# Splitting the attention operands into two fp16 parts instead of three, with the width of a head moved from the operands into the scale of the exponential

## The chip, the cores and the metric

The kernel runs on one core of a Trainium2 chip. The metric is the device time of one execution in microseconds (us), as the median of several executions. Engines are named as in the profile: PE is TensorE's matmul, PEld its weight load, DVE is VectorE, ACT is ScalarE, POOL is GpSimd, SP is the engine that issues the DMAs.

## The reference

The input x is 4 x 2048 tokens of 256 channels. Four residual layers follow each other; each normalises its input, computes, normalises the result and adds it. Only the first, an attention with 16 heads of 16 channels, is touched by the change:

```python
x = inputs.reshape(B, T, NUM_HEADS, HEAD_DIM).transpose(0, 2, 1, 3)
q = x * rotation_params[None, :, None, :]
k = x * entangle_params[None, :, None, :]
v = x
attn_scores = jnp.einsum('bhid,bhjd->bhij', q, k) * scale      # scale = 1 / sqrt(16)
attn_weights = jax.nn.softmax(attn_scores, axis=-1)
out = jnp.einsum('bhij,bhjd->bhid', attn_weights, v)
```

So a score is the sum over the 16 channels of a head of x_i * (rotation * entangle / 4) * x_j. The other three layers (a gated feed-forward, a linear attention with its own feed-forward, a feed-forward with integer weights) run afterwards in the function `later_layers`, which the change leaves as it is.

## The kernel before

`softmax_attention` runs first. x lies in SBUF as `xs`, 128 tokens on the partitions. The 4 x 16 = 64 heads (NHD) are taken in 8 groups of 8 (a group is 128 channels of one batch). For each group the tokens must lie along the free axis and the channels on the partitions, and fp32 values must be cut into fp16 parts so that the matmuls can take fp16 and still come out nearly as in fp32. That is `split_round`, four rounds of 512 tokens for a group: DVE copies to `staged`, PE turns four 128x128 blocks into the PSUM bank `TURN` (`turn_round`), DVE multiplies once by `q_factor` and once by `k_factor` (columns with the root of |rotation * entangle / 4| and its signed counterpart) into `qk`, and cuts each into a high part, the same high part scaled down, and a low part (`parts`, 2 x 3 parts). SP stores `parts` in DRAM (`split_dram`, `store_round`) and loads for each head a `qT` and a `kT` tile (`load_operands`: eight DMAs for a head, since both tiles hold their 64 rows twice, `COPIES`). The parts are placed so that one matmul over 64 rows gives high*high + low*high + high*low; two of the 64 rows (`BIAS`) are for a bias that only heads with large scores use.

A head has 16 blocks of 128 keys. For one block j and one half of the 2048 queries, `half_scores` makes 128x1024 scores in two PSUM banks (two matmuls); ACT takes the exponential of the 1024 columns in one instruction into `probs`; when both halves are done PE multiplies `probs` with `vals` (values and a column of ones) into `ACC`. There are 3 score slots in PSUM (`SLOTS`), 4 `probs` buffers, and PE works 3 blocks ahead (`AHEAD`). ACT has 64 x 32 = 2048 such exponentials in a row, with one immediate scale:

```python
nc.scalar.activation(probs[:, j % PROBS, half * T // 2:(half + 1) * T // 2], SCORES[slot_of(at)], ACT.Exp,
                     scale=OPERAND_SCALE ** -2).then_inc(exps_done, 1)
```

At the end of a head `finish` copies the sums, PE turns them and DVE divides. The rounds of the next group are spread over the first four heads of a group: PE turns one at j == 4 (`ROUND_AT`) and waits at j == 8 (`GENERAL_AT`) until DVE has read it (`round_read`).

Before the first head there is a start that nothing overlaps: DVE clears tiles and makes the factors (`rot_col`, `width`, `root`; POOL raises `width` to the power -0.5 as `inverse_root`), normalises the first batch (`norm`), does four rounds of group 0, SP stores them, waits for the stores and loads the operands of head 0; the weights of the later layers (three DMAs) are issued right behind these loads.

An activation in the later layers reads a bias from a column of SBUF, `hT` with `bias=W["b1"][:, 0, i:i + 1]` (128x512, Gelu, line 1006). The others, such as `gate` with `scale=DEQUANT / NORM_SCALE` (128x512, Silu, line 1033) and the copy `gated` (128x512, line 1041), have immediates only.

Of the kernel before, what the change touches and what calls it, by code (L numbers as in the profile page):

```python
# [7 lines left out]
AX = mybir.AxisListType  # L8
# [19 lines left out]
PARTS = 3  # L28
STRIP = 64
PARTS_MAX = 2  # L30
# [3 lines left out]
OPERAND_SCALE, LOW_SCALE, MAX_SCALE = 2.0 ** 2, 2.0 ** 11, 2.0 ** 15  # L34
# [61 lines left out]
def softmax_attention(nc, x_in, rot, ent, floats, ints, rows, weight_mem, row_mem, narrow, ident, heads_out):  # L96

    with ExitStack() as ctx:
# [8 lines left out]
        width, root, inverse_root = sb("width", [P, KC]), sb("root", [P, KC]), sb("inverse_root", [P, KC])  # L107
        rot_col, ent_col = sb("rot_col", [P, KC]), sb("ent_col", [P, KC])
        q_factor, k_factor = sb("q_factor", [P, KC]), sb("k_factor", [P, KC])
# [7 lines left out]
        qk = sb("qk", [P, 2, BANK])  # L117
# [20 lines left out]
        pool_init, consts, setup_step, root_ready = sem("pool_init"), sem("consts"), sem("setup_step"), sem("root_ready")  # L138
# [15 lines left out]
        SPLIT_STEPS = 3  # L154
        LOADS = len(COPIES) * 4 * 16
        WIDTH_READY = 1 + 4 * len(COPIES) + 2 + 3
# [4 lines left out]
        def _(sp):  # L161
            for dst, src in ((rot_row, rot), (ent_row, ent)):
                sp.dma_start(dst[:, :], src.rearrange("h d -> (h d)").partition_broadcast(P)).then_inc(rot_loaded, 16)

            for dst, src in ((rot_col, rot), (ent_col, ent)):
                for half in range(KC):
                    sp.dma_start(dst[:, half:half + 1], src[half * GH:(half + 1) * GH, :].rearrange("h d -> (h d)").unsqueeze(1)).then_inc(rot_loaded, 16)
# [9 lines left out]
            def load_operands(head, group, e):  # L177
# [9 lines left out]
                for at in COPIES:  # L187
                    sp.dma_start(qT[buf][at:at + 2 * D, :], src[0:2]).then_inc(qk_loaded[buf], 16)
                    sp.dma_start(qT[buf][at + LAST:at + LAST + D, :], src[2:PARTS]).then_inc(qk_loaded[buf], 16)
                    sp.dma_start(kT[buf][at:at + 2 * D, :], src[PARTS:PARTS + 2]).then_inc(qk_loaded[buf], 16)  # L190
                    sp.dma_start(kT[buf][at + LAST:at + LAST + D, :], src[PARTS + 2:2 * PARTS]).then_inc(qk_loaded[buf], 16)
# [36 lines left out]
        def _(pool):  # L228
# [16 lines left out]
            pool.wait_ge(setup_step, WIDTH_READY)  # L245
            pool.tensor_tensor(inverse_root[:, :], width[:, :], neghalf[:, 0:KC], ALU.pow).then_inc(root_ready, 1)
# [11 lines left out]
        def _(pe):  # L258
# [53 lines left out]

            for r in range(ROUNDS):
                if r > 0:
                    pe.wait_ge(round_read, r)
                turn_round(0, r)
# [52 lines left out]
        def _(act):  # L369
            for group in range(GROUPS):  # L370
                for at in range(GH * HALVES):
                    j, half = at // 2, at % 2
                    if half == 0:
# [3 lines left out]
                                         scale=OPERAND_SCALE ** -2).then_inc(exps_done, 1)  # L377

        @block.vector
        def _(dve):  # L380
# [9 lines left out]
            dve.wait_ge(rot_loaded, 16 * (2 + 2 * KC))  # L390
            setup.link(V.scalar_tensor_tensor(rot_col[:, :], rot_col[:, :], D ** -0.5, ent_col[:, :], ALU.mult, ALU.mult))
            setup.link(V.scalar_tensor_tensor(width[:, :], rot_col[:, :], -1.0, rot_col[:, :], ALU.mult, ALU.max))
            setup.link(V.tensor_scalar(width[:, :], width[:, :], TINY, None, ALU.max))
            assert setup.n == WIDTH_READY
            setup.done(V.scalar_tensor_tensor(rot_row[:, :], rot_row[:, :], D ** -0.5, ent_row[:, :], ALU.mult, ALU.mult))
            for t in vals:
                setup.done(V.memset(t[:, :, D:D + 1], 1.0))
            for at in COPIES:
                for t in kT:
                    setup.done(V.memset(t[at + BIAS:at + BIAS + PARTS_MAX, :], MAX_SCALE))  # L400
            dve.wait_ge(root_ready, 1)
            setup.done(V.reciprocal(root[:, :], inverse_root[:, :]))
# [59 lines left out]
            def prepare(head, group, e):  # L462
# [4 lines left out]
                for at in COPIES:  # L467
                    ins = V.memset(qT[buf][at + BIAS:at + BIAS + PARTS_MAX, :], 0.0)  # L468
# [892 lines left out]
```

## Time and profile before

| | |
|---|---|
| time, median of 3 runs | 3490.91 us (3488.72 to 3494.63) |
| the profiled execution | 3494.63 us, its span 3492.8 us |
| attention, from the first exponential to the last | 87.3 to about 1968 us of the span |
| busy ACT over the span | 2364.9 us (68%) |
| busy PE / DVE / POOL over the span | 3005.0 / 1536.6 / 215.5 us |
| DMA | 177.75 MB |

How to read it: the span is the time from the first to the last instruction of one execution taken by the hardware profiler. The kernel has two stages with different limits, attention up to about 1968 us and the later layers, so a share of the whole span says little; it is the stretch that counts. The granted TensorE clock is given as a share of full speed.

### The profile page before, as it was taken

How to read it: one execution, taken by the hardware profiler on the slowest of the kernel's cores; microseconds unless marked ns; L12 is line 12 of the kernel's file. 1: busy time of each engine (PE TensorE's matmuls, PEld its weight loads, DVE VectorE, ACT ScalarE, POOL GpSimd, SP SyncE). 2: the span in 40 equal slices, each digit the busy share in tenths (PEclk: the TensorE clock that was granted, in tenths of full speed). 3: DMA queues.
4: the chain of work that ended last, by engine and by line, in shares of the span. 5: the costliest groups of instructions: out<-in, count | busy, mean ns of one | idle time of the engine just before them, and what ended most of it. 6: DMA issues, size and time to landing. Idle time of an engine off the chain costs nothing. (4 is left out here: it accounts for less than half of the span.)

```text
span 3492.8 us, 48331 instructions
## 1 busy us (share of the span) xinstructions
PE 3005.0 (86%) x18048; PEld 1233.5 (35%) x18048; DVE 1536.6 (44%) x3537; ACT 2364.9 (68%) x2627; POOL 215.5 (6%) x184
## 2 busy tenths in 40 slices
PE   0999999999999999999999666579888888889996
PEld 0222222222222222222122244456666666656564
DVE  6234222312212223123121266656777777766664
ACT  0999999999999999999999622123333333333322
POOL 0000000000000000000000011101111111110110
PEclk9999999999999999999999878789999999999998
DMA  6211111111111111011011112111221111111010
GB/s 192 87 42 42 60 33 51 51 33 60 42 40 57 37 42 60 33 51 51 33 33 33 28 54 73 55 49 49 63 63 56 54 54 54 42 43 55 24 43 19
DMA packets 124719, 177.75 MB, mean 51 GB/s; under 512 B 41936, under 2 KB 99536, under 8 KB 124240
## 3 DMA queue, kind: packets, MB, share of 16 engines
q1 hardware_dynamic: 124496, 174.76, 15.7%
q8 instruction: 142, 2.33, 0.3%
q14 instruction: 81, 0.66, 0.1%
HBM read 107.62 MB, written 67.11 MB: 50 GB/s over the span
## 5 line engine op out<-in xcount | busy, mean ns | idle before, releaser
L376 ACT ACTIVATE probs<-ps 128x1024 f32<-128x1024 f32 x2048 | 1879.0, 1302 | 2.0 <-PE ps L278 1.8
L336 PE MATMUL ps<-probs,vals 128*32 128x512 f32 x8192 | 1091.4, 605 | 0.0
L278 PE MATMUL ps<-qT,kT 64*128 64x512 f16 x4096 | 756.9, 386 | 143.3 <-DMA kT<-split_dram 27.6
L278 PEld LDWEIGHTS ps<-qT,kT 64*128 64x128 f16 x4096 | 186.6, 93 | 1223.9 <-ACT probs L376 1133.4
L508 DVE COPY sums<-ps 128x512 f32<-128x512 f32 x64 | 44.3, 692 | 1125.7 <-PE ps L336 1125.7
L336 PEld LDWEIGHTS ps<-probs,vals 128*32 128x32 f32 x8192 | 161.4, 108 | 257.6 <-issue 244.2
L773 PE MATMUL layers_ps<-weight_mem,hT 128*128 128x256 f32 x1024 | 233.8, 388 | 0.0
L767 PE MATMUL layers_ps<-yT,weight_mem 128*128 128x512 f32 x512 | 227.8, 597 | 2.8 <-ACT hT L1006 2.8
L1033 ACT ACTIVATE gate<-layers_ps 128x512 f32<-128x512 f32 x96 | 57.3, 597 | 243.2 <-PE layers_ps L921 198.0
L773 PEld LDWEIGHTS layers_ps<-weight_mem,hT 128*128 128x128 f32 x1024 | 199.8, 197 | 29.3
L921 PE MATMUL layers_ps<-n4T,weight_mem 128*128 128x512 f16 x768 | 178.1, 388 | 31.4 <-DVE n4T L1256 23.4
L1006 ACT ACTIVATE hT<-layers_ps,weight_mem 128x512 f32<-128x512 f32 x128 | 87.2, 687 | 112.7 <-PE layers_ps L767 112.5
L773 PE MATMUL layers_ps<-weight_mem,uT 128*128 128x256 f32 x512 | 124.4, 404 | 14.8 <-DVE x L1213 11.3
L767 PEld LDWEIGHTS layers_ps<-yT,weight_mem 128*128 128x128 f32 x512 | 95.0, 191 | 116.1 <-issue 104.4
L468 DVE MEMSET qT<- 2x1024 uint32 x128 | 116.7, 912 | 36.4 <-issue 24.6
L1041 ACT ACTIVATE gated<-gate 128x512 f16<-128x512 f32 x96 | 59.5, 627 | 94.6 <-DVE gate L1266 94.5
L434 DVE TENSOR_SCALAR qk<-ps,q_factor 128x512 f32<-128x512 f32 x32 | 24.0, 751 | 225.6 <-PE ps L269 225.6
L921 PEld LDWEIGHTS layers_ps<-n4T,weight_mem 128*128 128x128 f16 x768 | 75.3, 100 | 126.4 <-issue 21.8
L773 PEld LDWEIGHTS layers_ps<-weight_mem,uT 128*128 128x128 f32 x512 | 104.4, 205 | 32.2 <-issue 11.5
L985 ACT ACTIVATE v_ones<-layers_ps 128x1024 f32<-128x1024 f32 x16 | 16.4, 1027 | 140.6 <-PE layers_ps L773 140.6
L739 POOL TENSOR_TENSOR rstd_x<-ve_x,neghalf_k 128x4 f32<-128x4 f32 x64 | 70.3, 1098 | 634.7 <-DVE ve_x L1088 634.7
L773 PE MATMUL layers_ps<-weight_mem,k_act 128*128 128x256 f32 x256 | 69.7, 433 | 35.2 <-ACT k_act L975 35.2
(157 smaller groups left out, 2726.8 us busy)
## 6 DMA issues: line engine op xcount, KB each, us to landing
split_dram<-parts SPq DMA_DIRECT2D x32, 768.0 KB, 3.7
qT<-split_dram SPq DMA_DIRECT2D x128, 128.0 KB
kT<-split_dram SPq DMA_DIRECT2D x128, 128.0 KB
xs<-in_x_dram SPq DMA_DIRECT2D x4, 2048.0 KB, 16.1
qT<-split_dram SPq DMA_DIRECT2D x128, 64.0 KB
kT<-split_dram SPq DMA_DIRECT2D x128, 64.0 KB
heads_dram<-result SPq DMA_DIRECT2D x64, 128.0 KB, 7.5
attn<-heads_dram SPq DMA_DIRECT2D x16, 512.0 KB, 5.5
```

The lines of the kernel that those rows point to most:

```text
L278: last = nc.tensor.matmul(SCORES[slot][:, n * BANK:(n + 1) * BANK], kT[buf][rows, j * P:(j + 1) * P], qT[buf][rows, q0:q0 + BANK], start=T ...
L336: mm = nc.tensor.matmul(ACC[32 * c:32 * c + 32, :], vals[buf][:, j, :], probs[:, j % PROBS, c * BANK:(c + 1) * BANK], start=(j == 0), stop ...
L376: nc.scalar.activation(probs[:, j % PROBS, half * T // 2:(half + 1) * T // 2], SCORES[slot_of(at)], ACT.Exp, scale=OPERAND_SCALE ** -2).th ...
L468: ins = V.memset(qT[buf][at + BIAS:at + BIAS + PARTS_MAX, :], 0.0)
L508: V.tensor_copy(sums[:, :], ACC).then_inc(sums_ready, 1)
L739: pool.tensor_tensor(rstd[l][:, :], ve[l][:, :], neghalf[:, :], ALU.pow).then_inc(sem("rstd_" + l), 1)
L767: last = nc.tensor.matmul(dst, w[:, k, i * P:(i + 1) * P], x[:, k, :], start=(k == 0), stop=(k == kk - 1))
L773: last = nc.tensor.matmul(dst, x[:, k, blk * P:(blk + 1) * P], w[:, k, :], start=(k == 0), stop=(k == kk - 1))
L921: last = nc.tensor.matmul(ps[:, a + i, :], W16[w][:, k, m * P:(m + 1) * P], n4T16[:, p, k, :], start=(p == k == 0), stop=(p == 1 and k == ...
L1006: A(hT[:, i, :], ps[:, 6 + i % 2, :], ACT.Gelu, bias=W["b1"][:, 0, i:i + 1]).then_inc(sem("gelu_done"), 1)
L1033: A(gate[:, m % 2, :], ps[:, up_bank(m), :], ACT.Silu, scale=DEQUANT / NORM_SCALE if exact16 else DEQUANT).then_inc(sem("silu_done"), 1)
L1041: A(gated16[:, 0, m, :], gate[:, m % 2, :], ACT.Copy).then_inc(sem("gated_high"), 1)
```

## The change

The factor of a head is no longer spread over q and k by a square root. Now q is x times 2^11 with no factor, and k is x times rotation * entangle / 4 divided by the largest such value of its head (`head_width`), times 2^11. Each is cut into two parts, high and (value - high), both read from PSUM, with no scaled-down copy; `kT` gets the high part of k twice. The largest value of a head comes back in ACT's exponential as its scale, which is now a column of SBUF, `exp_scale[:, head:head + 1]` (128x1, one value for each partition), in place of the immediate. The four loads of columns at the start and POOL's power fall away; instead PE turns `ent_row` (two transposes) and DVE reads one column for each half from PSUM. `store_round` writes 4 parts in place of 6.

```diff
--- before.py
+++ after.py
@@ -25,13 +25,12 @@
 AHEAD = 3
 ROUNDS = QC
 ROUND_AT, GENERAL_AT = 4, 8
-PARTS = 3
+PARTS = 2
 STRIP = 64
-PARTS_MAX = 2
 BIAS = 2 * D
 LAST = 3 * D
 COPIES = (0, STRIP)
-OPERAND_SCALE, LOW_SCALE, MAX_SCALE = 2.0 ** 2, 2.0 ** 11, 2.0 ** 15
+OPERAND_SCALE, MAX_SCALE = 2.0 ** 11, 2.0 ** 15
 TINY = 1e-30
 SAFE = 75.0
 PROBS = 4
@@ -104,9 +103,8 @@
         identb = sb("identb", [P, P], FP16)
         neghalf = sb("neghalf", [P, BB])
         rot_row, ent_row = sb("rot_row", [P, C]), sb("ent_row", [P, C])
-        width, root, inverse_root = sb("width", [P, KC]), sb("root", [P, KC]), sb("inverse_root", [P, KC])
-        rot_col, ent_col = sb("rot_col", [P, KC]), sb("ent_col", [P, KC])
-        q_factor, k_factor = sb("q_factor", [P, KC]), sb("k_factor", [P, KC])
+        head_width, head_inverse, exp_scale = sb("head_width", [P, H]), sb("head_inverse", [P, H]), sb("exp_scale", [P, H])
+        k_factor = sb("k_factor", [P, KC])
         stats, mv, ve, rstd = sb("stats", [P, BB, 6]), sb("mv", [P, BB, 2]), sb("ve", [P, BB]), sb("rstd", [P, BB])
         weighted = sb("weighted", [P, GH, BB, D])
         bound, widest = sb("bound", [P, GH, BB]), sb("widest", [P, 2, GH])
@@ -114,7 +112,6 @@
         widest_weight = sb("widest_weight", [P, 2])
         probs = sb("probs", [P, PROBS, T])
         staged = sb("staged", [P, QC, P])
-        qk = sb("qk", [P, 2, BANK])
         parts = [sb(f"parts{i}", [P, 2 * PARTS, BANK], FP16) for i in range(2)]
         qT = [sb(f"qT{i}", [P, T], FP16) for i in range(2)]
         kT = [sb(f"kT{i}", [P, T], FP16) for i in range(2)]
...
@@ -151,9 +148,9 @@
 
         MAX_USES = BB * QC + 2
         MAX_STEPS = 5
-        SPLIT_STEPS = 3
+        SPLIT_STEPS = 1
         LOADS = len(COPIES) * 4 * 16
-        WIDTH_READY = 1 + 4 * len(COPIES) + 2 + 3
+        FACTORS_SCALED = 1 + 4 * len(COPIES) + 2 + 1 + 2 + 4
 
         block = ctx.enter_context(nc.Block())
 
@@ -161,10 +158,6 @@
         def _(sp):
             for dst, src in ((rot_row, rot), (ent_row, ent)):
                 sp.dma_start(dst[:, :], src.rearrange("h d -> (h d)").partition_broadcast(P)).then_inc(rot_loaded, 16)
-
-            for dst, src in ((rot_col, rot), (ent_col, ent)):
-                for half in range(KC):
-                    sp.dma_start(dst[:, half:half + 1], src[half * GH:(half + 1) * GH, :].rearrange("h d -> (h d)").unsqueeze(1)).then_inc(rot_loaded, 16)
 
             def load_x(b):
                 sp.dma_start(xs[:, b * BB:(b + 1) * BB, :], x_in[b].rearrange("(k p) c -> p k c", p=P)).then_inc(x_loaded[b], 16)
@@ -185,10 +178,10 @@
                     sp.wait_ge(scores_ready, (head - 1) * HALVES)
                 src = split_dram[bass.ds(group, 1), :, e * D:(e + 1) * D, :].rearrange("g s p t -> (g s) p t")
                 for at in COPIES:
-                    sp.dma_start(qT[buf][at:at + 2 * D, :], src[0:2]).then_inc(qk_loaded[buf], 16)
-                    sp.dma_start(qT[buf][at + LAST:at + LAST + D, :], src[2:PARTS]).then_inc(qk_loaded[buf], 16)
-                    sp.dma_start(kT[buf][at:at + 2 * D, :], src[PARTS:PARTS + 2]).then_inc(qk_loaded[buf], 16)
-                    sp.dma_start(kT[buf][at + LAST:at + LAST + D, :], src[PARTS + 2:2 * PARTS]).then_inc(qk_loaded[buf], 16)
+                    sp.dma_start(qT[buf][at:at + 2 * D, :], src[0:PARTS]).then_inc(qk_loaded[buf], 16)
+                    sp.dma_start(qT[buf][at + LAST:at + LAST + D, :], src[0:1]).then_inc(qk_loaded[buf], 16)
+                    sp.dma_start(kT[buf][at:at + 2 * D, :], src[PARTS:PARTS + 1].broadcast_to([2, D, T])).then_inc(qk_loaded[buf], 16)
+                    sp.dma_start(kT[buf][at + LAST:at + LAST + D, :], src[PARTS + 1:PARTS + 2]).then_inc(qk_loaded[buf], 16)
 
             def store_result(head, buf):
                 sp.wait_ge(result_read, head + 2)
@@ -242,8 +235,6 @@
                 pool.wait_ge(bound_ready, group + 1)
                 pool.partition_all_reduce(widest[:, 1, :], widest[:, 0, :], P, bass.bass_isa.ReduceOp.max).then_inc(widest_ready, 1)
 
-            pool.wait_ge(setup_step, WIDTH_READY)
-            pool.tensor_tensor(inverse_root[:, :], width[:, :], neghalf[:, 0:KC], ALU.pow).then_inc(root_ready, 1)
             inverse_std(0)
             widest_of(0)
             widest_of(1)
@@ -310,6 +301,10 @@
                 pe.wait_ge(operands_ready, head + 1)
                 pe.wait_ge(qk_loaded[e % 2], (group * (GH // 2) + e // 2 + 1) * LOADS)
 
+            pe.wait_ge(setup_step, FACTORS_SCALED)
+            for half in range(KC):
+                last = nc.tensor.transpose(TURN[:, half * P:(half + 1) * P], ent_row[:, half * P:(half + 1) * P], ident[:, :])
+            last.then_inc(factors_turned, 1)
             for r in range(ROUNDS):
                 if r > 0:
                     pe.wait_ge(round_read, r)
@@ -369,12 +364,12 @@
         def _(act):
             for group in range(GROUPS):
                 for at in range(GH * HALVES):
-                    j, half = at // 2, at % 2
+                    j, half, head = at // 2, at % 2, (group * GH + at // HALVES) % H
                     if half == 0:
                         act.wait_ge(probs_free, group * GH * BB + j + 1)
                     act.wait_ge(scores_ready, group * GH * HALVES + at + 1)
                     nc.scalar.activation(probs[:, j % PROBS, half * T // 2:(half + 1) * T // 2], SCORES[slot_of(at)], ACT.Exp,
-                                         scale=OPERAND_SCALE ** -2).then_inc(exps_done, 1)
+                                         scale=exp_scale[:, head:head + 1]).then_inc(exps_done, 1)
 
         @block.vector
         def _(dve):
@@ -387,21 +382,22 @@
                     setup.done(V.memset(t[at + BIAS:at + BIAS + D, :], 0.0))
             for t in vals:
                 setup.done(V.memset(t[:, :, :], 0.0))
-            dve.wait_ge(rot_loaded, 16 * (2 + 2 * KC))
-            setup.link(V.scalar_tensor_tensor(rot_col[:, :], rot_col[:, :], D ** -0.5, ent_col[:, :], ALU.mult, ALU.mult))
-            setup.link(V.scalar_tensor_tensor(width[:, :], rot_col[:, :], -1.0, rot_col[:, :], ALU.mult, ALU.max))
-            setup.link(V.tensor_scalar(width[:, :], width[:, :], TINY, None, ALU.max))
-            assert setup.n == WIDTH_READY
-            setup.done(V.scalar_tensor_tensor(rot_row[:, :], rot_row[:, :], D ** -0.5, ent_row[:, :], ALU.mult, ALU.mult))
+            dve.wait_ge(rot_loaded, 16 * 2)
+            by_head = lambda t: t[:, :].rearrange("p (h d) -> p h d", h=H)
+            setup.link(V.scalar_tensor_tensor(rot_row[:, :], rot_row[:, :], D ** -0.5, ent_row[:, :], ALU.mult, ALU.mult))
             for t in vals:
                 setup.done(V.memset(t[:, :, D:D + 1], 1.0))
+            setup.link(V.tensor_reduce(head_width[:, :], by_head(rot_row), AX.X, ALU.max, apply_absolute_value=True))
+            setup.link(V.tensor_scalar(head_width[:, :], head_width[:, :], TINY, None, ALU.max))
+            setup.link(V.reciprocal(head_inverse[:, :], head_width[:, :]))
+            setup.link(V.tensor_tensor(by_head(ent_row), by_head(rot_row), head_inverse[:, :].unsqueeze(2).broadcast_to([P, H, D]), ALU.mult))
+            assert setup.n == FACTORS_SCALED
+            setup.done(V.tensor_scalar(exp_scale[:, :], head_width[:, :], OPERAND_SCALE ** -2, None, ALU.mult))
             for at in COPIES:
                 for t in kT:
-                    setup.done(V.memset(t[at + BIAS:at + BIAS + PARTS_MAX, :], MAX_SCALE))
-            dve.wait_ge(root_ready, 1)
-            setup.done(V.reciprocal(root[:, :], inverse_root[:, :]))
-            setup.link(V.scalar_tensor_tensor(k_factor[:, :], rot_col[:, :], OPERAND_SCALE, inverse_root[:, :], ALU.mult, ALU.mult))
-            setup.link(V.tensor_scalar(q_factor[:, :], root[:, :], OPERAND_SCALE, None, ALU.mult))
+                    setup.done(V.memset(t[at + BIAS:at + BIAS + PARTS, :], MAX_SCALE))
+            dve.wait_ge(factors_turned, 1)
+            setup.link(V.tensor_scalar(k_factor[:, :], TURN[:, 0:KC * P:P], OPERAND_SCALE, None, ALU.mult))
 
             def norm(b):
 
@@ -430,15 +426,14 @@
                 dve.wait_ge(round_full, group * ROUNDS + r + 1)
                 if not (isinstance(group, int) and group * ROUNDS + r < 2):
                     dve.wait_ge(split_stored[r % 2], (group * (ROUNDS // 2) + r // 2) * 16)
-                for i, factor in enumerate((q_factor, k_factor)):
-                    ins = V.tensor_scalar(qk[:, i, :], TURN, factor[:, group % KC:group % KC + 1], None, ALU.mult)
+                factors = (OPERAND_SCALE, k_factor[:, group % KC:group % KC + 1])
+                for i, factor in enumerate(factors):
+                    ins = V.tensor_scalar(out[:, i * PARTS, :], TURN, factor, None, ALU.mult)
+                ch.link(ins)
+                for i, factor in enumerate(factors):
+                    ins = V.scalar_tensor_tensor(out[:, i * PARTS + 1, :], TURN, factor, out[:, i * PARTS, :], ALU.mult, ALU.subtract)
                 ins.then_inc(round_read, 1)
                 dve.wait_ge(round_read, group * ROUNDS + r + 1)
-                high, low, high_down = out[:, 0:PARTS + 1:PARTS, :], out[:, 1:2 * PARTS:PARTS + 1, :], out[:, 2:PARTS + 2:2, :]
-                ch.link(V.tensor_copy(high, qk[:, :, :]))
-                V.tensor_scalar(high_down, high, 1 / LOW_SCALE, None, ALU.mult)
-                ch.link(V.tensor_tensor(qk[:, :, :], qk[:, :, :], high, ALU.subtract))
-                ch.link(V.tensor_scalar(low, qk[:, :, :], LOW_SCALE, None, ALU.mult))
                 dve.sem_inc(parts_ready, 1)
 
             def bounds(group):
...
```

## Rows read from the trace of the kernel before

**Rows 1.** The page: busy us of the engines; costliest group (busy us, mean ns).

```profile
PE 3005.0 (86%) x18048; PEld 1233.5 (35%) x18048; DVE 1536.6 (44%) x3537; ACT 2364.9 (68%) x2627; POOL 215.5 (6%) x184
...
L376 ACT ACTIVATE probs<-ps 128x1024 f32<-128x1024 f32 x2048 | 1879.0, 1302 | 2.0 <-PE ps L278 1.8
```

**Rows 2.** Busy time in two stretches: the attention, the later layers.

```profile
core 0: us, PE busy (x) PEld busy (x) DVE busy (x) ACT busy (x) POOL busy (x), PEclk, DMA share, GB/s
86.10:1965.00 1878.90, 1762.37 (x12622) 384.83 (x12618) 445.35 (x758) 1876.88 (x2046) 11.74 (x11) 1.00 0.14 45
1965.00:3492.80 1527.80, 1237.44 (x5412) 845.47 (x5408) 1032.89 (x2669) 487.89 (x582) 198.35 (x161) 0.91 0.16 50
```

**Rows 3.** Waits from 110 to 1840 us: total us, times, longest us.

```profile
DVE sums L508 <- PE ps L336: 1001.5, 59, 25.1
...
DVE qk L434 <- PE ps L269: 194.4, 27, 7.2
...
ACT probs L376 <- PE ps L278: 1.6, 7, 0.2
```

**Rows 4.** Timeline of ACT in the first head: start us, us, count.

```profile
93.11 29.44 ACT L376 ACTIVATE probs<-ps 128x1024 f32<-128x1024 f32 x32 [0.20 <-PE ps L278]
```

**Rows 5.** Groups of ACT in the later layers, by form.

```profile
L1006 ACT ACTIVATE hT<-layers_ps,weight_mem 128x512 f32<-128x512 f32 x128 | 87.2, 687 | 112.7 <-PE layers_ps L767 112.5
...
L1033 ACT ACTIVATE gate<-layers_ps 128x512 f32<-128x512 f32 x96 | 57.3, 597 | 243.2 <-PE layers_ps L921 198.0 <-DVE gated L1273 45.0
```

**Rows 6.** Timeline of ACT in the last 95 us.

```profile
3400.17 1.26 ACT L1006 ACTIVATE hT<-layers_ps,weight_mem 128x512 f32<-128x512 f32 x2
...
3411.51 0.69 ACT L1006 ACTIVATE hT<-layers_ps,weight_mem 128x512 f32<-128x512 f32 x1 [1.03 <-PE layers_ps L767]
3412.10 1.05 ACT L1027 ACTIVATE x_kept<-x 128x1024 f32<-128x1024 f32 x1
...
3418.17 0.60 ACT L1033 ACTIVATE gate<-layers_ps 128x512 f32<-128x512 f32 x1 [1.13 <-PE layers_ps L921]
3418.67 0.62 ACT L1041 ACTIVATE gated<-gate 128x512 f16<-128x512 f32 x1
```

**Rows 7.** Timeline of the start: the factors of a head.

```profile
11.84 0.10 DVE L391 SCALAR_TENSOR_TENSOR rot_col<-rot_col,ent_col 128x2 f32<-128x2 f32 x1
...
12.38 0.43 DVE L395 SCALAR_TENSOR_TENSOR rot_row<-rot_row,ent_row 128x256 f32<-128x256 f32 x1
...
13.35 1.76 DVE L400 MEMSET kT<- 2x2048 f16 x1 [0.48 <-issue]
...
21.67 0.17 DVE L402 RECIPROCAL root<-inverse_root 128x2 f32<-128x2 f32 x1
...
22.13 5.32 DVE L412 BATCH_NORM_STATS2 stats<-xs 128x6 f32<-128x256 f32 x16
```

**Rows 8.** Timeline of one round at the start.

```profile
38.81 0.75 DVE L434 TENSOR_SCALAR qk<-ps,q_factor 128x512 f32<-128x512 f32 x1 [1.21 <-PE ps L269]
39.48 0.74 DVE L434 TENSOR_SCALAR qk<-ps,k_factor 128x512 f32<-128x512 f32 x1
...
43.42 0.43 DVE L429 COPY staged<-xs 128x512 f32<-128x512 f32 x1
```

**Rows 9.** Groups of DVE by form, in the later layers.

```profile
L1256 DVE SCALAR_TENSOR_TENSOR n4T<-layers_ps,n4T 128x1024 f16<-128x1024 f32 x16 | 19.6, 1225 | 53.2 <-ACT n4T L1014 53.2
```

**Rows 10.** Timelines of SP and ACT, end of the start.

```profile
62.27 0.36 SPq L174 DMA_DIRECT2D split_dram<-parts  x1
66.03 0.77 SPq L188 DMA_DIRECT2D qT<-split_dram  x1
...
70.36 0.41 SPq L191 DMA_DIRECT2D kT<-split_dram  x1
70.82 0.42 SPq L203 DMA_DIRECT2D weight_mem<-in_floats_dram  x1
...
86.01 1.28 ACT L376 ACT_TABLE_LOAD   x1 [86.01 <-PE ps L278]
```

More of the change, by code:

```diff
@@ L137, in softmax_attention @@
         x_loaded = [sem(f"x_loaded{b}") for b in range(B)]
-        pool_init, consts, setup_step, root_ready = sem("pool_init"), sem("consts"), sem("setup_step"), sem("root_ready")
+        pool_init, consts, setup_step, factors_turned = sem("pool_init"), sem("consts"), sem("setup_step"), sem("factors_turned")
         var_ready, rstd_ready, normed, norm_step = sem("var_ready"), sem("rstd_ready"), sem("normed"), sem("norm_step")
@@ L467, in prepare @@
                 for at in COPIES:
-                    ins = V.memset(qT[buf][at + BIAS:at + BIAS + PARTS_MAX, :], 0.0)
+                    ins = V.memset(qT[buf][at + BIAS:at + BIAS + PARTS, :], 0.0)
                 ins.then_inc(bias_clear, 1)
@@ L492, in prepare @@
                         for at in COPIES:
-                            ins = V.tensor_copy(qT[buf][at + BIAS:at + BIAS + PARTS_MAX, r * T // 2:(r + 1) * T // 2], TURNB[at + BIAS:at + BIAS + PARTS_MAX, :])
+                            ins = V.tensor_copy(qT[buf][at + BIAS:at + BIAS + PARTS, r * T // 2:(r + 1) * T // 2], TURNB[at + BIAS:at + BIAS + PARTS, :])
                         ins.then_inc(max_free, 1)
```

## The prediction, written before the changed kernel was run

> **What bounds the kernel now.** I read the busy times of the page first. ACT is busy 68% of the span, PE 86% [rows 1], and neither share says what bounds, because the kernel has two stages. The second view, busy time by stretch, parts them. From 86.1 to 1965 us ACT is busy 1876.9 of 1878.9 us with 2046 instructions. After 1965 us it is busy a third of the time, in layers that the change does not touch [rows 2]. What is to be seen there is that attention has a pace: 1876.88 / 2046 = 0.917 us for each exponential of 1024 columns, and 64 x 32 = 2048 of them follow each other. The timeline of the first head says the same: 32 exponentials in 29.44 us [rows 4].
>
> PE is busy 93.8% of that stretch, at a granted clock of 1.00 [rows 2], so it has to be asked whether it is PE that sets the pace. The waits answer that. In 1730 us ACT waited for scores 7 times, 1.6 us in all, while DVE waited 1001.5 us for the last matmul of a head [rows 3]. So what ACT takes for one exponential is multiplied by 2048 and lies on the path; DVE, the splitting and the DMAs of the groups 1 to 7 lie beside it. The exception is the start: ACT's first instruction, a table load, begins at 86.01 us [rows 10]. The timeline of the start is the chain: factors, the first batch, four rounds, the store, the loads.
>
> **Part 1, the scale of the exponential becomes a column.** The scale was an immediate and is now read from SBUF, 128x1, by each of the 2048 instructions on the path. The trace has no exponential with a column, so I price it by its neighbours, the activations of 512 columns with PSUM as source. Gelu at L1006 reads a column as its bias and takes 687 ns on average; Silu at L1033 has immediates alone and takes 597 ns [rows 5]. The difference is 90 ns.
>
> A duration is not yet a pace, since these instructions overlap. So I look at the start of an instruction and that of the next where ACT did not wait between them: from a Gelu to the copy after it 3412.10 - 3411.51 = 0.59 us, from a Silu to the copy after it 3418.67 - 3418.17 = 0.50 us [rows 6]. That is again 0.09 us, now in the pace. I take 90 ns: 2048 x 0.090 = +184.3 us, the new pace 1.007 us, a head 32.2 us in place of 29.3. Nothing hides it, for ACT has no idle time there.
>
> The bounds: the two Gelus that follow each other end 1.26 - 0.69 = 0.57 us apart [rows 6]. Against 0.50 that is 0.07, and 2048 x 0.07 = 143 us. The starts are rounded to 0.01 us, so the difference of two intervals may be 0.10: 205 us. The form (a scale instead of a bias, Exp instead of Gelu) is not in the trace; that both are columns of one value for each partition is why I take the same price.
>
> The Trainium skill, page "ScalarE: Activation LUTs", in the part headed "What ACT_TABLE_LOAD costs", speaks against the change. It states that each such pointer operand adds about 93 ns to an ACTIVATE, that one with immediates takes 186 ns plus 0.833 ns for each column, and that neighbours overlap by about 93 ns. By its difference alone the term would be an estimated 2048 x 93 ns = 190 us. By its whole formula the new pace would be 1.039 us and the term 250 us; the pace of 0.917 us that the trace shows is under the formula's 0.946 for the old form, so the trace decides, and I use differences of rows.
>
> **Part 2, the rounds.** After PE's four transposes DVE now does two reads of PSUM, a cast, a scaling, a subtraction and a last scaling; from its first read to the next round's copy it is 43.42 - 38.81 = 4.61 us [rows 8]. It will do four instructions of 512 columns that read PSUM: two multiplications and two multiply-subtracts. The first kind starts at a distance of 39.48 - 38.81 = 0.67 us and takes 0.75 [rows 8]. The second kind, PSUM with an fp16 operand and an fp16 result, takes 1225 ns for 1024 columns [rows 9]; with the same fixed part as the multiplication that is about 0.7 for 512. So 3 x 0.67 + 0.75, and about 0.15 for the wait between the kinds and the last hand-over (an estimate from the gaps of the start [rows 7, 8]), makes 2.9 to 3.0 us. A round saves 1.65 us, four at the start 6.6 us. The lower bound is a multiply-subtract that takes 1.2 us at 512 columns too: then a round saves 0.6, four 2.4.
>
> The other 28 rounds save the same on DVE, which is worth nothing while DVE waits for PE. But `round_read` now comes after all four reads, not after two: `TURN` is held about 3.0 us in place of 1.5. PE's wait for it stands four blocks behind the transposes (j == 4 to j == 8), 8 x 0.917 = 7.3 us [rows 2], and DVE was already waiting for PE in all 27 of these rounds [rows 3]. So it costs nothing; queued behind that wait are the scores three blocks ahead, and if the cover were gone it would be 28 x 1.5 = 42 us.
>
> **Part 3, the factors.** Three small instructions ahead of `rot_row` (11.84 to 12.38, 0.54 us) and three behind the clearing (21.67 to 22.13, 0.46 us) fall away [rows 7]. Added are a reduction and a product over 256 columns (each near 0.43, like L395 [rows 7]), three instructions over 16 columns and one over two (each near 0.17), and waits for each other (about 0.05 each): 1.8 us. Net +0.8 us. PE's two transposes of the factors and their wait lie beside the four clearings from 13.35 to 21.67 [rows 7]; without that cover they would be about 1 us. POOL's power and the four column loads end before DVE needs anything, so their removal gives nothing.
>
> **Part 4, the DMAs.** A store is 512 KB in place of 768. From the issue of the last store of group 0 to the first load it is 66.03 - 62.27 = 3.76 us [rows 10]; if two thirds of that are transfer, a third fewer bytes save 0.7 us (bounds 0 and 1.25). The eight loads for a head keep their rows and sizes, the high part of k being read twice in place of a third part. They are issued in 4.8 us, the weights right behind them at 70.82, and the scores only begin at about 86 [rows 10]. Order and sizes stay, so I keep these 20 us. If the loads landed as soon after their issue as the store does, 3.8 us, the first exponential would come 12 us earlier; nothing in the change does that, and it is the bound on this side. DVE (bounds of group 0, operands) then still ends before the loads do, for its end moves forward with the rounds. Later loads have a head of 29 us to land in.
>
> **The sum.** Start: +0.8 - 6.6 - 0.7 = -6.5 us, ACT's first instruction at about 79.5. Attention: +184.3. Later layers: 0. Together +177.8. The profiled execution took 3494.63 us with a span of 3492.8, so a profiled execution would take 3672.4; it is the slowest of the three runs shown, 3.7 above their median. On the median: 3490.91 + 177.8 = 3669 us.
>
> **The rivals.**
> - *The column is read ahead and costs nothing; the kernel is not slower.* An exponential lasts 1302 ns on average at a pace of 917, so it starts some 385 ns before the one ahead of it has ended [rows 1, 2]. If its column is fetched in that time, the pace stays as long as the fetch is shorter than 385 ns, and 90 ns is. Then only the start is left: 3490.91 - 6.5 = 3484.4 us, a gain of 0.19%. For it speaks that the two Gelus overlap far less, so they don't show the case of a full queue. Against it speaks that the 0.09 us are in the distance of the starts, thus in the engine's own occupation. Chance 0.10.
> - *The overlap is lost as well.* If ACT has to end one exponential before it reads the next column, the pace would be the time of one that stands alone. For 512 columns a Silu takes 0.60 at a distance of 0.50 [rows 6], so an overlap of 0.10 would be lost too: 2048 x 0.19 = 389 us, 3874 us. Against it: the Gelu takes 0.69 at a distance of 0.59, so it keeps that overlap. Chance 0.03.
> - *PE becomes the bound.* With ACT slower PE has 27.5 us of work in a head of 32.2 [rows 2], more room than now. Only a granted clock under 27.5 / 32.2 = 0.85 through the attention could take it, and the stretch has 1.00 now, the later layers 0.91 [rows 2]. At 0.8 a head would be 34.4 us and the kernel about 3810. Chance 0.02.
> - *The change brings what it does on DVE and in bytes.* 32 rounds x 1.65 = 53 us less DVE, a third fewer bytes stored; if DVE set the pace this would be 3438 us. The 1001.5 us of waiting [rows 3] speak against it. Chance 0.01.
>
> **Chances and range.** The forecast (a column costs 0.07 to 0.10 us of pace) has 0.84. Its bounds: low 3490.91 + 143 - 6.5 = 3627, high 3490.91 + 205 - 2 = 3694. The hidden case would be 140 us away with little between, so I don't stretch to it; the range is 3630 to 3692, and leaves out somewhat under 2 in 10. A measurement of this kernel can tell about 0.2%, 7 us, from no change. The hidden case lies on that line, so half of its 0.10 is faster and half the same; the last rival adds 0.01 to faster. Slower 0.89, same 0.05, faster 0.06.
>
> **What would show it.** Right: the group of exponentials has a busy time near 2063 us, the end of the attention comes near 2146 us, a head lasts 32.2 us, ACT still hardly waits for scores and PE's busy share of the attention falls to about 86%; in the start, about 3.0 us from the first read to the next copy, and the table load near 79.5. Wrong: a pace of 0.917 says that the column is fetched in the overlap. A pace above 1.02, with idle time on ACT, says that another engine has become late. A table load before 75 or after 84 says that the loads beside the weights do not keep their time.

## The result, and the profile after

The changed kernel takes 3663.15 us in the median (3660.44 to 3665.08, 4 runs) against 3492.77 us (3488.72 to 3494.92, 4 runs): 1.0489 times as long, 95% interval 1.047 to 1.0506. That is 170 us more; the prediction had 178 and a range from 3630 to 3692.

The page of the changed kernel, busy times of the engines and the costliest group; [rows 1] is its counterpart:

```profile
PE 3020.7 (83%) x18050; PEld 1239.1 (34%) x18050; DVE 1483.3 (41%) x3473; ACT 2545.0 (70%) x2627; POOL 214.3 (6%) x183
...
L371 ACT ACTIVATE probs<-ps,exp_scale 128x1024 f32<-128x1024 f32 x2048 | 2058.6, 1587 | 0.2 <-PE ps L269 0.2
```

The 2048 exponentials went from a busy time of 1879.0 us to 2058.6: 179.6 us, or 87.7 ns each. ACT still hardly waits: 0.2 us ahead of them, 2.0 before. The same by stretch, where [rows 2] answers; the columns are start and end, length, then busy time of PE, PEld, DVE, ACT and POOL, the granted clock, the DMAs' share and GB/s:

```profile
core 0: us, PE busy (x) PEld busy (x) DVE busy (x) ACT busy (x) POOL busy (x), PEclk, DMA share, GB/s
80.50:2139.00 2058.50, 1782.63 (x12638) 394.14 (x12638) 398.79 (x702) 2058.33 (x2048) 11.76 (x11) 1.00 0.11 37
2139.30:3658.70 1519.40, 1231.22 (x5392) 841.52 (x5388) 1032.13 (x2669) 485.13 (x578) 198.06 (x161) 0.92 0.16 50
```

The attention took 1881.0 us before, from the first exponential at 87.3 to the end of the last at 1968.35, and takes 2058.8 us now, 80.5 to 2139.3. PE's work in it is nearly the same, 1782.6 us against 1762.4 in a stretch 2 us short of the whole, so its share is down from 93.8% to 86.6%, with the clock still at 1.00. One head, as in [rows 4]:

```profile
86.76 32.40 ACT L371 ACTIVATE probs<-ps,exp_scale 128x1024 f32<-128x1024 f32 x32 [0.15 <-PE ps L269]
```

32 exponentials in 32.40 us. The waits show where the other engines went, from 110 to 2100 us; [rows 3] answers:

```profile
DVE sums L503 <- PE ps L331: 1268.7, 62, 27.7
...
PE ps L269 <- ACT probs L371: 263.4, 880, 1.3
...
DVE parts L431 <- PE ps L260: 213.2, 27, 8.0
```

The kernel before has this row for PE, from 110 to 1840 us:

```profile
PE ps L278 <- ACT probs L376: 20.3, 34, 1.0
```

The window is longer now (1990 us, not 1730), so it is the single waits that compare: DVE waits 20.5 us on average for the end of a head, 17.0 before. PE waits for ACT 880 times in place of 34, and ACT is no longer in the list as one that waits for scores. Nothing that ACT depends on has become late.

The start, the factors first, to be held against [rows 7]:

```profile
11.84 0.36 DVE L387 SCALAR_TENSOR_TENSOR rot_row<-rot_row,ent_row 128x256 f32<-128x256 f32 x1
...
12.29 0.40 DVE L390 TENSOR_REDUCE head_width<-rot_row 128x16 f32<-128x256 f32 x1
...
13.70 0.69 PE L306 MATMUL ps<-ident,ent_row 128*128 128x128 f32 x2 [13.70 <-DVE ent_row L393]
...
20.86 1.76 DVE L398 MEMSET kT<- 2x2048 f16 x1 [0.38 <-issue]
22.65 0.16 DVE L400 TENSOR_SCALAR k_factor<-ps 128x2 f32<-128x2 f32 x1
22.85 5.32 DVE L408 BATCH_NORM_STATS2 stats<-xs 128x6 f32<-128x256 f32 x16
```

The two transposes on PE lie beside the clearings, and the first batch begins at 22.85 in place of 22.13. A round, as in [rows 8], from DVE's first read of PSUM to the next copy:

```profile
39.55 0.69 DVE L431 TENSOR_SCALAR parts<-ps 128x512 f16<-128x512 f32 x1 [1.21 <-PE ps L260]
40.16 0.74 DVE L431 TENSOR_SCALAR parts<-ps,k_factor 128x512 f16<-128x512 f32 x1
40.93 0.69 DVE L434 SCALAR_TENSOR_TENSOR parts<-ps,parts 128x512 f16<-128x512 f32 x1
41.54 0.74 DVE L434 SCALAR_TENSOR_TENSOR parts<-ps,k_factor,parts 128x512 f16<-128x512 f32 x1
...
42.43 0.43 DVE L425 COPY staged<-xs 128x512 f32<-128x512 f32 x1
```

42.43 - 39.55 = 2.88 us in place of 4.61. Then the last store, the loads and the weights on SP's queue, and ACT's first instruction, as in [rows 10]:

```profile
51.52 4.93 SPq L167 DMA_DIRECT2D split_dram<-parts  x2
59.11 0.77 SPq L181 DMA_DIRECT2D qT<-split_dram  x1
...
63.24 0.41 SPq L184 DMA_DIRECT2D kT<-split_dram  x1
63.69 0.42 SPq L196 DMA_DIRECT2D weight_mem<-in_floats_dram  x1
```

```profile
79.17 1.28 ACT L371 ACT_TABLE_LOAD   x1 [79.17 <-PE ps L269]
```

The first load is issued at 59.11 (66.03 before) and the table load begins at 79.17 (86.01 before).

The books, for the two profiled executions: start -6.8, exponentials +179.6, idle time of ACT ahead of them -1.8, later layers 1519.4 in place of 1524.5, -5.1. The sum is +165.9, and the spans are 3658.7 and 3492.8. The -5.1 can't be put down to an edit: in the profiled executions of the ten experiments, all with the same code after the last exponential, that stretch took 1522.3 to 1527.6 us, and the two that differ least from the changed kernel (two columns, weights later) took 1523.3 and 1523.2.

### The profile page after: what moved, and what is told of

Read it like the earlier page. It is cut to its first block and busy times, and to the rows that moved or that the text cites. A ratio compares the mean times of both kernels' runs of the same rounds, so it can differ in the third digit from the quotient of the medians.

```text
span 3658.7 us, 48266 instructions
## 1 busy us (share of the span) xinstructions
PE 3020.7 (83%) x18050; PEld 1239.1 (34%) x18050; DVE 1483.3 (41%) x3473; ACT 2545.0 (70%) x2627; POOL 214.3 (6%) x183
## 5 line engine op out<-in xcount | busy, mean ns | idle before, releaser
L371 ACT ACTIVATE probs<-ps,exp_scale 128x1024 f32<-128x1024 f32 x2048 | 2058.6, 1587 | 0.2 <-PE ps L269 0.2
L269 PE MATMUL ps<-qT,kT 64*128 64x512 f16 x4096 | 779.4, 387 | 299.7 <-ACT probs L371 274.4
L269 PEld LDWEIGHTS ps<-qT,kT 64*128 64x128 f16 x4096 | 195.2, 92 | 1409.4 <-ACT probs L371 1276.2
L431 DVE TENSOR_SCALAR parts<-ps 128x512 f16<-128x512 f32 x32 | 22.1, 692 | 244.8 <-PE ps L260 244.8
```

Source lines behind the costliest of these rows:

```text
L269: last = nc.tensor.matmul(SCORES[slot][:, n * BANK:(n + 1) * BANK], kT[buf][rows, j * P:(j + 1) * P], qT[buf][rows, q0:q0 + BANK], start=T ...
```

## The experiments

All runs have the kernel before beside them on the same chip; its medians were 3490.78 to 3491.6 us.

**The column alone, on the kernel before.**

```diff
+        exp_scale = sb("exp_scale", [P, H])
...
-                                         scale=OPERAND_SCALE ** -2).then_inc(exps_done, 1)
+                                         scale=exp_scale[:, head:head + 1]).then_inc(exps_done, 1)
...
+            setup.done(V.memset(exp_scale[:, :], OPERAND_SCALE ** -2))
```

> The kernel before with one thing changed: the scale of the exponential is read from a column of SBUF that holds the same constant in every row. Theory (the column costs ACT some 88 ns of its own time for each exponential, whatever else changed): pace 1.005 us, exponentials busy 2059 us, attention from 87 to about 2148 us, median about 3492 + 179 = 3671 us. Rival (the pace of the changed kernel comes from its other edits, such as the other values or transfers): pace 0.917, 3492 us.

Measured: 3667.42 us (3666.52 to 3671.8), ratio 1.0504, interval 1.0488 to 1.052. The group of exponentials on its page:

```profile
L377 ACT ACTIVATE probs<-ps,exp_scale 128x1024 f32<-128x1024 f32 x2048 | 2057.4, 1580 | 0.7 <-PE ps L279 0.7
```

(2057.4 - 1879.0) / 2048 = 87.1 ns. The values, the transfers and the splitting are those of before, and the whole loss is there. The rival that put it down to the other edits falls.

**Two parts, but an immediate scale.** The width of a head stays in k (`rot_row` is transposed instead of `ent_row`).

```diff
...
-                                         scale=exp_scale[:, head:head + 1]).then_inc(exps_done, 1)
+                                         scale=OPERAND_SCALE ** -2).then_inc(exps_done, 1)
...
-            setup.link(V.tensor_reduce(head_width[:, :], by_head(rot_row), AX.X, ALU.max, apply_absolute_value=True))
-            setup.link(V.tensor_scalar(head_width[:, :], head_width[:, :], TINY, None, ALU.max))
-            setup.link(V.reciprocal(head_inverse[:, :], head_width[:, :]))
-            setup.link(V.tensor_tensor(by_head(ent_row), by_head(rot_row), head_inverse[:, :].unsqueeze(2).broadcast_to([P, H, D]), ALU.mult))
...
-            setup.done(V.tensor_scalar(exp_scale[:, :], head_width[:, :], OPERAND_SCALE ** -2, None, ALU.mult))
...
```

> The changed kernel with the width of a head left in k and an immediate scale, so that the largest value of a head, its inverse and the column fall away. Theory: pace back at 0.917 us, the shorter start kept and about 1.3 us shorter still by four small instructions fewer; table load near 78 us, median 3492 - 8 = 3484 us. Rival (the pace is the column's only in part): between 3500 and 3660 us.

Measured: 3486.45 us (3483.75 to 3493.61, 11 runs), ratio 0.9989, interval 0.998 to 0.9998. The exponentials and ACT's first instruction:

```profile
L370 ACT ACTIVATE probs<-ps 128x1024 f32<-128x1024 f32 x2048 | 1879.0, 1305 | 2.0 <-PE ps L268 1.8
```

```profile
77.71 1.28 ACT L370 ACT_TABLE_LOAD   x1 [77.71 <-PE ps L268]
```

The pace is back to the last digit, 1879.0 us, and the start is 8.3 us shorter than before. So the loss is the column's. The rest of the change is worth 8.3 us in the start and some 4 us in the medians, with an interval that ends just under 1. The difference between the two is within what the later layers vary: they took 1527.6 us in this profile and 1524.5 in that of the kernel before.

**Two columns.** A column of zeros as the bias, beside the column of the scale.

```diff
...
-                                         scale=exp_scale[:, head:head + 1]).then_inc(exps_done, 1)
+                                         bias=exp_bias[:, head:head + 1], scale=exp_scale[:, head:head + 1]).then_inc(exps_done, 1)
...
```

> The changed kernel with a second column, of zeros, as the bias of each exponential. Theory (each column is fetched by itself in the engine's own time): another 88 ns, pace 1.093 us, 3663 + 180 = 3843 us. Rival (both columns are fetched together, so the second is free): pace 1.005, 3663 us. Rival (a fetch that the queue of instructions partly hides): something between.

Measured: 3847.52 us (3846.66 to 3848.38), ratio 1.1021, interval 1.1001 to 1.1041.

```profile
L372 ACT ACTIVATE probs<-ps,exp_bias,exp_scale 128x1024 f32<-128x1024 f32 x2048 | 2242.7, 1879 | 0.0
```

(2242.7 - 2058.6) / 2048 = 89.9 ns for the second column, 87.7 for the first. The second costs what the first costs, so the two rivals, a free second column and a price partly hidden, fall. The mean duration, 1879 ns, is 784 ns above the pace of 1095; that this is no measure of overlap is shown below, under the rivals.

**Exponentials of 512 columns, with an immediate and with a column.** The same edit on the form with two parts and an immediate scale, and on the changed kernel: 4096 instructions in place of 2048.

```diff
...
+                    for n in range(2):
+                        ins = nc.scalar.activation(probs[:, j % PROBS, half * T // 2 + n * BANK:half * T // 2 + (n + 1) * BANK],
+                                                   SCORES[slot_of(at)][:, n * BANK:(n + 1) * BANK], ACT.Exp, scale=...)
...
```

(The `scale=...` stands for the immediate in the one kernel and for the column in the other.)

> Two parts and an immediate scale, each exponential cut into two of 512 columns, 4096 in all. From the pace of 0.917 us for 1024 columns and 0.50 from a Silu of 512 to the next instruction: pace 0.49, busy 4096 x 0.49 = 2010 us, about 3486 + 130 = 3617 us. The price of a column is the difference to the next kernel.

> The changed kernel with each exponential cut into two of 512 columns. Theory (a column costs 88 ns for each instruction, however wide): 4096 x 88 ns = 360 us above the immediate form, pace 0.58. Rival (the column slows each element, 88 ns / 1024 = 0.086 ns): 44 ns for one, 180 us above the immediate form, the same price as with 1024 columns.

Measured: 3611.22 us (3610.89 to 3611.54) and 3977.27 us (3976.37 to 3978.17). Their groups of exponentials, the immediate form first:

```profile
L371 ACT ACTIVATE probs<-ps 128x512 f32<-128x512 f32 x4096 | 2008.0, 1220 | 0.6 <-PE ps L268 0.6
```

```profile
L372 ACT ACTIVATE probs<-ps,exp_scale 128x512 f32<-128x512 f32 x4096 | 2369.4, 1689 | 1.2 <-PE ps L269 1.0
```

(2369.4 - 2008.0) / 4096 = 88.2 ns. At half the width a column costs the same for each instruction, and twice as much in all. It is a fixed price of the instruction, not a slower stream of elements. The two immediate forms give what lies beside the stream: 0.490 us for 512 columns and 0.917 for 1024 differ by 0.427. If the time grows evenly with the columns, which two sizes can't show, an estimated 0.063 us of an instruction are left beside them.

**The weights later, on the changed kernel.** Part 4 of the prediction left the 20 us of the loads alone. This asks what they are.

```diff
-            sp.dma_start(weight_mem[:, 0:FLOAT_COLS], floats).then_inc(weights_loaded, 16)
...
                         load_operands(head + 1, group, e + 1)
+                        if isinstance(group, int) and group == 0 and e == 1:
+                            sp.dma_start(weight_mem[:, 0:FLOAT_COLS], floats).then_inc(weights_loaded, 16)
...
```

> The changed kernel with the three loads of the later layers' weights issued in head 1 instead of right behind the loads of head 0. Theory (head 0's loads are held up by the weights' transfers beside them): table load near 68 us instead of 79, the whole 11 us shorter, about 3652 us. Rival (the loads of 4 KB rows take that time by themselves): table load at 79, 3663 us. DVE is done with the operands of head 0 at about 67 us, so it can't come much earlier than 68.

Measured: 3661.63 us (3659.95 to 3661.83), ratio 1.0487, interval 1.0471 to 1.0503. SP's queue, ACT's first instruction, and busy time by stretch (the same two stretches of the changed kernel follow in a fence of their own):

```profile
59.12 0.77 SPq L181 DMA_DIRECT2D qT<-split_dram  x1
...
63.25 0.41 SPq L184 DMA_DIRECT2D kT<-split_dram  x1
63.70 0.62 SPq L181 DMA_DIRECT2D qT<-split_dram  x1
```

```profile
75.85 1.28 ACT L372 ACT_TABLE_LOAD   x1 [75.85 <-PE ps L270]
```

```profile
core 0: us, PE busy (x) PEld busy (x) DVE busy (x) ACT busy (x) POOL busy (x), PEclk, DMA share, GB/s
63.00:71.00 8.00, 0.00 (x0) 0.00 (x0) 3.12 (x7) 0.00 (x0) 0.40 (x1) 1.00 0.27 85
71.00:79.00 8.00, 2.07 (x8) 0.44 (x8) 0.00 (x0) 3.13 (x3) 0.00 (x0) 1.00 0.13 50
```

```profile
63.00:71.00 8.00, 0.00 (x0) 0.00 (x0) 3.11 (x7) 0.00 (x0) 0.40 (x1) 1.00 0.95 254
71.00:79.00 8.00, 0.52 (x4) 0.30 (x6) 0.00 (x0) 0.00 (x0) 0.00 (x0) 1.00 0.96 286
```

The table load moved by 3.3 us, not by 11. With the weights the DMAs carry 254 to 286 GB/s in these 16 us; without them only 85 and 50, with a share of 0.27 and 0.13, and the scores still begin 12 us after the last issue for head 0. My theory had the cause wrong for over two thirds of the time. The edit does not leave head 0's loads alone, though: those of head 1 take the place of the weights behind them, from 63.70 us on.

**Both together, and what makes the loads slow.** The rest is built on the form with an immediate scale and the weights in head 1.

> Two parts, immediate scale, weights issued in head 1. The weights' place gave 3.3 us at the start with the column, and should give the same here: table load near 74.4 us, about 3483 us.

Measured: 3483.39 us (3481.18 to 3489.44, 11 runs), ratio 0.9976, interval 0.9967 to 0.9985, and the table load:

```profile
74.39 1.28 ACT L371 ACT_TABLE_LOAD   x1 [74.39 <-PE ps L269]
```

Three variants of the loads follow. The first issues half of head 0's loads from ACT's queue:

```diff
...
+                for at in COPIES[:1] if isinstance(head, int) and head == 0 else COPIES:
+                    load_copy(sp, src, buf, at)
...
+            for stored in split_stored:
+                act.wait_ge(stored, ROUNDS // 2 * 16)
+            load_copy(act, split_dram[0:1, :, 0:D, :].rearrange("g s p t -> (g s) p t"), 0, COPIES[1])
...
```

> The kernel of the run before this one, with four of the eight loads for head 0 issued from ACT's queue, at the same time as SP issues the other four. If the issue (4.8 us for eight) is on the path, the table load comes 2 us earlier, near 72 us, about 3481 us. If the slow transfer of the 4 KB rows sets the end, as the low rate of the DMAs says, it stays at 74 us.

Measured: 3482.60 us (3481.67 to 3485.48), ratio 0.9974, interval 0.9964 to 0.9983. ACT's queue and its first instruction:

```profile
57.62 1.50 ACTq L155 DMA_DIRECT2D qT<-split_dram  x1
...
60.22 0.46 ACTq L158 DMA_DIRECT2D kT<-split_dram  x1
75.42 1.28 ACT L377 ACT_TABLE_LOAD   x1 [75.42 <-PE ps L272]
```

All eight are issued 1.5 us earlier, and the table load is 1 us later than without, where 72 or 74 us had been expected. The edit also brings the loads of head 1 forward, from 62.21 to 59.99 us, beside those of head 0. So it shows that issuing in this way gains nothing, and not what the issue alone is worth. The second lets head 1's loads wait until head 0's have landed, the third cuts each load into two with rows of 2 KB:

```diff
...
+                if isinstance(head, int) and head == 1:
+                    sp.wait_ge(qk_loaded[0], LOADS)
...
```

```diff
...
+                    for h in range(2):
+                        t = slice(h * T // 2, (h + 1) * T // 2)
+                        sp.dma_start(qT[buf][at:at + 2 * D, t], src[0:PARTS, :, t]).then_inc(qk_loaded[buf], 16)
...
```

> Two parts, immediate scale, weights in head 1, and head 1's loads issued only when head 0's have landed. If the loads of head 0 share slow DMA engines with those of heads 1 and 2, queued right behind them, they land some microseconds earlier: table load clearly before 74.4, down to 68 (DVE is done with head 0's operands at 65.5), about 3478 us. If they are slow by themselves, table load at 74.4 and 3483 us.

> Two parts, immediate scale, weights in head 1, each load cut into two of 2 KB rows, 16 for a head. If fewer bytes for each row spread the load better over the DMA engines, it lands earlier in spite of 4.8 us more of issue: table load near 72. If what counts is bytes on the busiest engine or the issue, it comes later, 74 to 79, and the whole is 0 to 5 us longer than 3483 us.

Measured: 3483.81 us (3479.48 to 3488.12), ratio 0.9977, interval 0.9967 to 0.9986; and 3481.10 us (3479.24 to 3488.76), ratio 0.9974, interval 0.9964 to 0.9983. Their table loads, in this order:

```profile
72.57 1.28 ACT L373 ACT_TABLE_LOAD   x1 [72.57 <-PE ps L271]
```

```profile
72.83 1.28 ACT L373 ACT_TABLE_LOAD   x1 [72.83 <-PE ps L271]
```

Each is 1.6 to 1.8 us earlier than 74.39. In the first of the two that is the neighbours' part: with the weights gone as well it comes to 77.71 - 72.57 = 5.1 us. In the second the loads of head 1 are issued later too, at 66.66 us in place of 62.21, because sixteen loads now stand ahead of them. So it does not part the size of the rows from the neighbours.

The first of the two also shows what holds the time between the last issue and the first scores, for SP's queue goes on only when all eight loads of head 0 have landed. Its rows, and the busy time of a stretch in which only these loads are under way:

```profile
61.87 0.42 SPq L185 DMA_DIRECT2D kT<-split_dram  x1
...
71.75 0.62 SPq L182 DMA_DIRECT2D qT<-split_dram  x1
...
71.87 1.47 PE L271 MATMUL ps<-qT,kT 64*128 64x512 f16 x6 [20.07 <-DMA kT<-split_dram]
```

```profile
core 0: us, PE busy (x) PEld busy (x) DVE busy (x) ACT busy (x) POOL busy (x), PEclk, DMA share, GB/s
66.00:71.00 5.00, 0.00 (x0) 0.00 (x0) 0.07 (x1) 0.00 (x0) 0.00 (x0) 1.00 0.13 52
```

The last issue ends at 62.29 us, the loads have landed at 71.75, 9.5 us later, and PE starts 0.12 us after that. DVE had been done with head 0's operands since 65.5 us. So it is the transfers that PE waits for. A share of 0.13 is about two of the 16 DMA engines, and the packets that the trace records from 66 to 71 us are of 4096 bytes, two under way at nearly all times, 0.16 us each. Of the 192 rows of a head 128 belong to the four loads of 32 rows, and two at a time these would take an estimated 128 / 2 x 0.16 = 10.2 us. The loads of 16 rows fit the four bursts of up to 16 packets at once before 63.5 us. Why the others go by twos stays open, and loads of another form were not tried.

The medians of the four variants lie within 3 us and their intervals overlap, so which of them is best can't be told. The lowest of them, 3481 us, is 0.26% under the kernel before by the ratio of the runs, and 5% under the changed one. It holds k in fp16 with the width of its head in it, so heads with much wider weights may leave the range of fp16, which the changed kernel avoids; that was not tried.

## Why the prediction was right, and where it was off

**What bounds.** That ACT's pace sets the attention held. All that was taken from DVE and the DMAs came to nothing after the start: 53.3 us less busy time on DVE over the kernel (1536.6 to 1483.3), 8.4 MB less in DMA, and no gain.

**Part 1.** Forecast 90 ns for each exponential, 184.3 us; measured 87.7 ns, 179.6 us. The neighbours carried over, Gelu to Exp, bias to scale, 512 to 1024 columns, and the size experiment says why: the price belongs to the instruction. The pace was forecast as 1.007 and came out as 1.005. The rule of the Trainium skill (page "ScalarE: Activation LUTs", part "What ACT_TABLE_LOAD costs"), about 93 ns for each pointer operand, gives an estimated 190 us. The first column measures 87.7 and the second 89.9 here, a little less. By the whole formula of that page the pace would have been an estimated 1.039 us. The trace has 1.005.

**Part 2.** A round was to save 1.65 us and saves 1.73 (4.61 to 2.88), and the multiply-subtracts take 0.69 and 0.74 us, the near end of the bounds. The longer hold of `TURN` was to be covered, and is: ACT did not wait for scores once from 110 to 2100 us.

**Part 3.** +0.8 forecast, +0.72 measured (22.13 to 22.85), with PE's transposes beside the clearings.

**Part 4.** The store was to save 0.7 us. The first load is issued 66.03 - 59.11 = 6.92 us earlier; 0.72 were lost ahead of the rounds and the four rounds gave 4 x 1.73 = 6.92, so 6.92 + 0.72 - 6.92 = 0.72 are left for the store. That this meets the 0.7 is in part luck. The share of two thirds for the transfer was a guess, and the sum was not what it says: a third of two thirds of 3.76 is 0.84. The loads kept their time: 20.06 us from the first issue to the table load, 19.98 before. The start came to -6.84 against -6.5.

**The sum.** +172.8 us for start and attention together, less 1.8 of idle time on ACT that I had not counted, is +171.0 from the two profiles; the forecast was 177.8, and the medians differ by 170.4. The term that was mis-sized is the price of a column, 2.3 ns too high, times 2048: 4.7 us.

**The rivals.** The column read ahead, at 0.10, failed: of the 90 ns that were forecast 88 stood in the pace. Its premise, that an exponential starts 385 ns before the one ahead of it has ended, came from the mean duration, and that was misread. The first exponentials of the kernel before, of the changed one and of the one with two columns are

```profile
87.31 5.61 ACT L376 ACTIVATE probs<-ps 128x1024 f32<-128x1024 f32 x6
```

```profile
80.47 6.14 ACT L371 ACTIVATE probs<-ps,exp_scale 128x1024 f32<-128x1024 f32 x6
```

```profile
80.57 19.82 ACT L372 ACTIVATE probs<-ps,exp_bias,exp_scale 128x1024 f32<-128x1024 f32 x18
```

Less the pace of all but one, that is 5.61 - 5 x 0.917 = 1.02 us, 6.14 - 5 x 1.005 = 1.11 and 19.82 - 17 x 1.095 = 1.20 for the first of each. Each is 0.11 us above its pace, so the overlap is 0.11 us in all three. The means are longer because the recorded durations grow from one exponential to the next, by some 13 ns without a column and 8 with one, until a wait takes them back; the ends stay one pace apart. The lost overlap failed too: the pace rose by the column alone. PE did not become the bound, its clock in the attention stayed at 1.00. Beside them, the bound in part 4, that the loads might land 12 us sooner, pointed at the weights behind them. Moving these gave 3.3, and keeping head 1's loads away as well gave 1.8 more.

## What to carry to other kernels

First find the engine whose pace sets the stretch and multiply every change of one of its instructions by their number: 88 ns is nothing, and 2048 times 88 ns was 5% of this kernel. A gain on engines that wait (53 us of DVE, 8.4 MB of stores) is worth only what lies in the part that nothing overlaps, here 7 us. And where a factor differs only from head to head, put it off the path, here into k, before giving it to the instruction that runs all the time.

## What the runs showed of the hardware

- An activation's recorded duration in a full queue is not its cost: the means are 1302, 1587 and 1879 ns at a pace of 917, 1005 and 1095 ns, and 1.02, 1.11 and 1.20 us where the queue had just been empty. The difference of durations between the first two, 285 ns, would have put the price at three times what it is.
- A column costs ACT 87 to 90 ns for each instruction, at 512 and 1024 columns, for scale and for bias, the first and the second alike.
- Head 0's loads in rows of 4 KB, with nothing beside them from 66 to 71 us, moved at 52 GB/s with a DMA share of 0.13, two packets under way at a time. With the weights beside them the DMAs carried 254 to 286 GB/s.
- The stretch after the attention, with unchanged code, took 1519.4 to 1527.6 us from one kernel's profiled execution to another's, so a few us between two kernels need not be an edit's. Within one kernel the longer executions have the lower mean granted clock, as 3483.75 us at 0.963 and 3493.61 us at 0.960 with two parts and an immediate scale.
